# Gated cross-attention and gated feed-forward attention on one core: the first key tile's exponentials move into the ring, and the plan's steps are set anew

## The diff under test

The exponentials of all eight key tiles of a half now lie in the ring, which keeps its 7 and 10 places. `added`/`added_f` holds the running sum alone. The first addition of a half (tile 1) reads two ring places (tiles 0 and 1) and writes the sum buffer; before, it added tile 1 onto tile 0 in place. It therefore no longer waits for tile 0's `PV`, and it is now this addition, and no longer the exponential of tile 0, that waits for the `sm` of two halves earlier. The ring place of tile 0 comes free when its `PV` and the addition of tile 1 are done. Exponentials, additions and matmuls are as many as before. All steps in `AT` (places in the turn and offsets, of both phases) are replaced by other numbers, so the order on every engine differs through the whole kernel.

```diff
     def ring(self, T, e):
 
         t = T - TURN * self.first
-        return (t - t // TT - 1) * self.G + e
+        return t * self.G + e
 
     def ring_prior(self, T, e):
 
         m = self.ring(T, e) - self.NP
-        if T % TT == 0 or m < 0:
+        if m < 0:
             return None
         s, head = divmod(m, self.G)
-        return s + s // (TT - 1) + 1 + TURN * self.first, head
+        return s + TURN * self.first, head
+
+    def added_by(self, T, e):
+
+        return self.adds(T + (T % TT == 0), e)
...
-AT = (dict(p=[6.85, 18.67, 24.27, 59.8], over=16.35, held=1.78, mx0=-6.87, mxn=8.2,
...
-      dict(p=[3.46, 20.78, 34.23, 52.32], over=5.91, held=0.03, mx0=-6.14, mxn=10.85,
...
+AT = (dict(p=[-10.74, 22.42, 16.22, 61.26], over=16.42, held=1.24, mx0=-7.79, mxn=13.53,
...
+      dict(p=[0.65, 21.25, 34.78, 52.67], over=5.81, held=0.2, mx0=-6.11, mxn=10.71,
...
                 if prior:
                     r = prior[0]
-                    after += [("PV", r), ("ad", *prior) if ph.is_added(r) else ("sm", r // TT)]
-                if jt == 0:
-                    after += [("sm", h - 2)] + ([("sm", h - 1)] if h == HALVES * B else [])
...
+                    after += [("PV", r), ("ad", max(r, r // TT * TT + 1), prior[1]) if r % TT < TT - ph.APART else ("sm", r // TT)]
...
                 if ph.is_added(T):
-                    self.add(("ad", T, e), "pool", T + 0.2 * e, [("ex", T, e), ("ad", T, e - 1), ("ad", T - 1, e), ("PV", T - T % TT)])
+                    self.add(("ad", T, e), "pool", T + 0.2 * e, [("ex", T, e), ("ad", T, e - 1), ("ad", T - 1, e)] + [("sm", x) for x in (h - 2, h - 1) if jt == 1 and (x == h - 2 or h == HALVES * B)])
...
         def exp_buffer(T, e):
 
             ph = stage(T // TURN)
-            if T % TT == 0:
-                i = T // TT % 2 * ph.G + e
-                return added[:, i, :] if i < 4 else added_f[:, i - 4, :]
             i = ph.ring(T, e) % ph.NP
             return probs[:, i, :] if i < X.NP else more[:, i - X.NP, :]
+
+        def sum_buffer(h, e):
+
+            i = h % 2 * stage(h // HALVES).G + e
+            return added[:, i, :] if i < 4 else added_f[:, i - 4, :]
...
                         pool.wait_ge(probs_ok, ph.scores(T, e))
                         if T % TT == 1:
-
-                            pool.wait_ge(weighed, T)
+                            if h >= 2:
+
+                                wait_full(pool, ("sm", h - 2), *([("sm", h - 1)] if h == HALVES * B else []))
+                            first = exp_buffer(T - 1, e)
                         else:
 
                             pool.wait_ge(added_ok, ph.adds(T - 1, e))
-                        pool.tensor_tensor(onto, onto, exp_buffer(T, e), ALU.add).then_inc(added_ok, 1)
+                            first = onto
+                        pool.tensor_tensor(onto, first, exp_buffer(T, e), ALU.add).then_inc(added_ok, 1)
...
-                            if ph.is_added(last):
-                                act.wait_ge(added_ok, ph.adds(last, head))
+                            if last % TT < TT - ph.APART:
+                                act.wait_ge(added_ok, ph.added_by(last, head))
```

More of the change, by code:

```diff
@@ L105, in copied @@
         return g // 2 + 1 if e < PHASES[0].G else (g - NG * B) // 2 + 1
-AT = (dict(p=[6.85, 18.67, 24.27, 59.8], over=16.35, held=1.78, mx0=-6.87, mxn=8.2, ctx=[5.28, 7.08, 92.2], load=[-42.24, -58.52], norm=[103.6, -14.1], turned=[33.14, 28.56], vp=[18.54, 5.67], out=[-1.35, 4.59], xr=35.76, split=-93.56, off={"ad": 10.89, "ln": 13.28, "pka": -7.16, "pkl": -7.65, "s2": 5.61, "gt": -1.09, "sma": 14.32, "trl": 16.05, "l2": 5.5, "mx": -3.7, "tra": 6.67, "mxr": -8.41, "PV": 2.95, "S": 2.01, "ca": -30.7, "cd": -13.64, "ce": -10.24, "ci": -27.64, "cl": -5.67, "co": 9.11, "cx": -0.37, "cxl": 0.39, "cz": -10.82, "ev": 12.95, "ex": -11.37, "fb": 0.63, "fh": -21.51, "fi": -7.22, "fl": 9.26, "fr": -2.46, "fs": -1.74, "hs": -2.5, "hsl": -6.77, "hw": -9.79, "la": -8.55, "lb": -5.09, "mc": 1.64, "md": -31.71, "ml": -9.86, "mt": 1.52, "ol": 14.64, "op": -4.54, "ope": -6.49, "pk": -10.53, "pq": 0.15, "pqa": 0.54, "pql": 0.27, "sd": 6.07, "sm": 5.29, "st": 12.66, "tr": -7.53, "vl": 9.83, "vp": -10.78, "vpe": -9.15, "vs": -6.84, "wh": 18.41, "wl": -6.17, "wlo": -12.82, "wo": 1.7, "wr": -1.3, "ws": 14.48, "wv": 20.04, "xb": 17.46, "xl": -6.4, "xq": 3.94, "xr": 11.56}),
-      dict(p=[3.46, 20.78, 34.23, 52.32], over=5.91, held=0.03, mx0=-6.14, mxn=10.85, load=[133.81, -4.64], norm=[178.04, 25.19], turned=[-71.7, -7.43], vp=[40.5, 2.68], out=[5.82, 1.79], xr=-55.89, off={"trl": 1.28, "ad": 4.83, "tra": -4.77, "l2": 26.02, "cp": -4.87, "hsl": -0.59, "ev": 2.42, "ln": -6.2, "hs": 16.13, "sma": -11.82, "pqa": 4.0, "pkl": -9.77, "s3": -24.84, "pka": 2.89, "ssa": -16.74, "PV": -0.06, "S": 0.08, "ex": 7.98, "ga": 6.43, "ge": -3.9, "gm": -9.46, "gs": 14.88, "gt": -11.25, "hr": 3.06, "hw": -23.07, "la": -0.84, "lb": -7.41, "mc": 16.47, "md": 13.31, "ml": 26.1, "mt": -0.35, "mx": 0.93, "mxr": 15.12, "ol": -13.48, "op": 2.95, "ope": 9.99, "pk": 0.46, "pq": -1.1, "s2": 9.98, "s3p": -14.76, "sd": -9.19, "sm": -0.4, "ss": 0.01, "st": -4.68, "tr": -3.95, "vl": 20.36, "vp": 0.15, "vpe": -17.28, "vs": -13.05, "wl": 14.18, "wo": -20.86, "wv": -22.85, "xb": 7.48, "xl": 22.66, "xq": -5.51, "xr": -6.92}))
@@ new lines @@
+AT = (dict(p=[-10.74, 22.42, 16.22, 61.26], over=16.42, held=1.24, mx0=-7.79, mxn=13.53, ctx=[2.08, 2.73, 58.15], load=[-33.12, 17.86], norm=[53.39, 12.68], turned=[7.34, -3.18], vp=[4.93, 9.92], out=[0.35, 3.88], xr=-56.86, split=-42.98, off={"ad": 17.06, "ln": 12.51, "pka": -27.14, "pkl": -18.6, "s2": 5.61, "gt": -1.09, "sma": -2.44, "trl": 34.76, "l2": -13.28, "mx": 1.7, "tra": -8.08, "mxr": -7.56, "PV": 5.37, "S": 3.93, "ca": -41.62, "cd": -7.45, "ce": 0.2, "ci": -33.98, "cl": 7.32, "co": 13.15, "cx": 2.28, "cxl": 9.2, "cz": 13.22, "ev": 19.17, "ex": -4.53, "fb": -9.42, "fh": -21.55, "fi": -21.2, "fl": 10.7, "fr": -2.19, "fs": 18.57, "hs": 2.38, "hsl": -6.49, "hw": -7.76, "la": -17.74, "lb": -21.5, "mc": -0.51, "md": -23.74, "ml": -10.78, "mt": -5.45, "ol": 27.15, "op": -2.94, "ope": -14.18, "pk": -9.71, "pq": -1.35, "pqa": 8.62, "pql": 10.81, "sd": 10.49, "sm": 5.8, "st": 7.09, "tr": 7.65, "vl": 12.46, "vp": -8.65, "vpe": -22.03, "vs": -8.02, "wh": 12.78, "wl": -13.12, "wlo": 4.89, "wo": -2.88, "wr": -9.98, "ws": 1.58, "wv": 19.15, "xb": 11.7, "xl": -15.31, "xq": 1.9, "xr": 20.19}),
+      dict(p=[0.65, 21.25, 34.78, 52.67], over=5.81, held=0.2, mx0=-6.11, mxn=10.71, load=[161.88, -45.13], norm=[215.12, 17.03], turned=[-5.26, 20.08], vp=[40.87, 2.66], out=[2.65, 2.13], xr=-8.49, off={"trl": -3.07, "ad": 5.24, "tra": -1.72, "l2": 28.46, "cp": -4.87, "hsl": 12.98, "ev": 6.38, "ln": -4.6, "hs": 19.34, "sma": -23.95, "pqa": 4.4, "pkl": -2.62, "s3": -7.65, "pka": 12.84, "ssa": -10.68, "PV": 0.78, "S": 0.58, "ex": 20.28, "ga": 6.95, "ge": -4.5, "gm": -19.2, "gs": -5.89, "gt": -16.86, "hr": 2.33, "hw": -31.27, "la": 13.76, "lb": -1.01, "mc": 26.43, "md": 8.21, "ml": 18.13, "mt": -4.45, "mx": 0.17, "mxr": 21.16, "ol": -7.62, "op": 4.61, "ope": 15.08, "pk": 0.32, "pq": -1.57, "s2": -0.69, "s3p": -21.54, "sd": -6.35, "sm": -10.38, "ss": -0.35, "st": 11.9, "tr": -31.19, "vl": -3.49, "vp": 0.07, "vpe": -28.86, "vs": -3.46, "wl": 28.08, "wo": -20.03, "wv": -30.58, "xb": 13.36, "xl": 28.22, "xq": -9.51, "xr": -18.59}))
@@ L202, in attend @@
                     r = prior[0]
-                    after += [("PV", r), ("ad", *prior) if ph.is_added(r) else ("sm", r // TT)]
-                if jt == 0:
-                    after += [("sm", h - 2)] + ([("sm", h - 1)] if h == HALVES * B else [])
-                    after += [("ws", w) for w in range(4)] if T == 0 else []
-                elif ph.ffn and not prior:
+                    after += [("PV", r), ("ad", max(r, r // TT * TT + 1), prior[1]) if r % TT < TT - ph.APART else ("sm", r // TT)]
+                elif ph.ffn:
                     after += [("sm", HALVES * B - 1), ("PV", TURN * B - 1)]
+                else:
+                    after += [("ws", w) for w in range(4)]
                 self.add(("ex", T, e), "act", T - 1 + 0.2 * e, after)
                 if ph.is_added(T):
-                    self.add(("ad", T, e), "pool", T + 0.2 * e, [("ex", T, e), ("ad", T, e - 1), ("ad", T - 1, e), ("PV", T - T % TT)])
+                    self.add(("ad", T, e), "pool", T + 0.2 * e, [("ex", T, e), ("ad", T, e - 1), ("ad", T - 1, e)] + [("sm", x) for x in (h - 2, h - 1) if jt == 1 and (x == h - 2 or h == HALVES * B)])
             after = [("ex", T, G - 1), ("PV", T - 1)]
@@ L926, in _ @@
                         _, T, e = it
-                        onto = exp_buffer(T - T % TT, e)
+                        h = T // TT
+                        onto = sum_buffer(h, e)
                         pool.wait_ge(probs_ok, ph.scores(T, e))
                         if T % TT == 1:
-                            pool.wait_ge(weighed, T)
+                            if h >= 2:
```

(20 more changed lines are left out.)

## The program it belongs to

```python
# x: (8, 1024, 512), ctx: (8, 1024, 384), all float32
xn = layernorm(x)
q, k, v = xn @ Wq, ctx @ Wk, ctx @ Wv                  # 8 heads of 64
a = softmax(q @ k.T * 64 ** -0.5) @ v
x = x + tanh(g_xattn) * (a @ Wo + bo)
xn = layernorm(x)
q, k, v = heads(xn @ Wq.T + bq), heads(xn @ Wk.T + bk), heads(xn @ Wv.T + bv)   # 16 heads of 32
q = (q / norm(q) + query_embedding) * softplus(temperature)
h = softmax(q @ k.T / sqrt(32)) @ v
out = h * gates(h).sum(-1, keepdims=True)              # one shared head, 3 best of 15 routed
x = x + tanh(g_ffn) * (out @ Wp.T + bp)
```

## Where the time went without the edit

| | before |
|---|---|
| median of 3 runs | 4596.27 us |
| the runs | 4593.71, 4596.27, 4602.74 us |
| profiled execution's own time | 4595.59 us |
| its span | 4593.8 us |
| TensorE busy | 4350.3 us, 95% |
| GpSimd busy | 3338.4 us, 73% |
| VectorE busy | 2881.1 us, 63% |
| ScalarE busy | 2528.2 us, 55% |
| mean granted TensorE clock | 0.985 of full speed |

### One profiled run, no edit

The page is one execution under the profiler, slowest core; times in us unless marked ns, Lnnn a source line. Parts: engine busy times, 40 slices in busy tenths (PEclk is TensorE's granted clock), DMA queues, the critical chain, the costliest instruction groups (busy, mean ns, idle before and its releaser), DMA issues.

```text
span 4593.8 us, 67810 instructions
## 1 busy us (share of the span) xinstructions
PE 4350.3 (95%) x21568; PEld 2348.5 (51%) x21568; DVE 2881.1 (63%) x3955; ACT 2528.2 (55%) x4641; POOL 3338.4 (73%) x2667
## 2 busy tenths in 40 slices
PE   4899999999999999999999999999999999999997
PEld 3455555555555555554445444544454454544443
DVE  4455656464646464676777767676777667677661
ACT  2353535454535454546666666567557666565664
POOL 1566666767666667558888878778788879677897
PEclk7899999999999999999999999999999999999999
DMA  7476766666656666653435345354443454362532
GB/s 230 129 194 173 205 173 197 178 194 182 182 168 184 174 177 175 169 147 104 136 106 173 90 136 154 83 155 117 124 143 103 124 152 106 112 181 70 146 109 83
DMA packets 516175, 682.26 MB, mean 149 GB/s; under 512 B 42736, under 2 KB 371952, under 8 KB 506608
## 3 DMA queue, kind: packets, MB, share of 16 engines
q1 hardware_dynamic: 515824, 677.92, 52.7%
HBM read 323.57 MB, written 150.99 MB: 103 GB/s over the span
## 4 chain that ended last, share of the span: by engine, by line
PE 80%; issue 8%; ACT 4%; DVE 4%; POOL 2%; DMA 2%; SPq 0%; ACTq 0%; POOLq 0%; DVEq 0%
PE aux L957 28%; PE aux L1049 19%; PE aux L1063 18%; PE aux L1031 7%; PE aux L1075 4%; DVE nm L1404 2%; ACT probs L1247 2%; PE aux L1001 1%; POOL added_f L936 1%; PE aux L1083 1%; PE aux L977 1%; POOL added L936 1%; ACT more L1247 1%; DMA xs<-in_x 1%; DMA v_kept<-v_out 0%
## 5 line engine op out<-in xcount | busy, mean ns | idle before, releaser
L936 POOL TENSOR_TENSOR added<-added,probs 128x512 f32<-128x512 f32 x1433 | 1792.0, 1289 | 773.7 <-PE aux L1063 620.7
L1404 DVE TENSOR_REDUCE nm<-aux 128x2 f32<-128x1024 f32 x1536 | 1810.9, 1220 | 581.9 <-PE aux L1031 581.4
L1247 ACT ACTIVATE probs<-aux 128x512 f32<-128x512 f32 x2151 | 1172.3, 603 | 876.1 <-PE aux L1049 740.0
L1049 PE MATMUL aux<-stack 128*128 128x512 f32 x4096 | 1323.0, 427 | 76.5 <-ACT probs L1247 36.5
L1049 PEld LDWEIGHTS aux<-stack 128*128 128x128 f32 x4096 | 711.4, 189 | 740.7 <-issue 284.0
L1063 PE MATMUL aux<-probs,v 128*32 128x512 f32 (+1 forms) x4302 | 934.5, 610 | 4.3 <-ACT probs L1247 2.3
L936 POOL TENSOR_TENSOR added_f<-added_f,probs 128x512 f32<-128x512 f32 x537 | 672.3, 1287 | 119.6 <-PE aux L1063 73.8
L957 PE MATMUL aux<-xT_hi,wqk 128*128 128x512 f32 x1536 | 560.4, 404 | 1.0 <-ACT more L1247 0.6
L1031 PE MATMUL aux<-ck_hi,cq_hi 32*128 32x512 f32 (+1 forms) x3072 | 453.9, 483 | 53.3 <-DVE nm L1404 35.8
L1031 PEld LDWEIGHTS aux<-ck_hi,cq_hi 32*128 32x128 f32 (+1 forms) x3072 | 181.0, 185 | 512.4 <-issue 511.0
L957 PE MATMUL aux<-wvo,parts 128*128 128x512 f32 x1536 | 400.2, 403 | 10.6 <-issue 10.2
(11 more groups left out here) (132 smaller groups left out, 4387.4 us busy)
## 6 DMA issues: line engine op xcount, KB each, us to landing
wqk<-w_split SPq DMA_DIRECT2D x256, 256.0 KB, 3.8
wvo<-w_split SPq DMA_DIRECT2D x64, 1024.0 KB, 7.2
parts<-h_kept SPq DMA_DIRECT2D x128, 512.0 KB, 3.9
stack<-cq_hi SPq DMA_DIRECT2D x128, 256.0 KB, 5.2
stack<-ck_hi SPq DMA_DIRECT2D x128, 256.0 KB, 5.5
v_kept<-v_out SPq DMA_DIRECT2D x128, 256.0 KB, 2.3
v<-v_kept SPq DMA_DIRECT2D x64, 512.0 KB, 4.4
h_kept<-h_hi SPq DMA_DIRECT2D x128, 256.0 KB, 2.8
```

Source lines behind the costliest of these rows:

```text
L936: pool.tensor_tensor(onto, onto, exp_buffer(T, e), ALU.add).then_inc(added_ok, 1)
L1049: ins = pe.matmul(out, stack[:, g % 2, e * ph.SLOTS + ks, jt * P:(jt + 1) * P], stack[:, g % 2, e * ph.SLOTS + qs, n * HALF:(n + 1) * HALF ...
L1247: act.activation(exp_buffer(T, e), aux[:, o.bank["S", T, e], :], ACT.Exp, scale=ph.SCALE).then_inc(probs_ok, 1)
L1404: dve.tensor_reduce(nm[:, half, first:first + 2 * TT - t:TT], aux[:, b:b + 2, :], axis=AX.X, op=ALU.max, negate=True).then_inc(emptied["dv ...
```

## Measured

Change in run time: -0.15%.

The changed kernel takes 4588.5 us (median of 20 runs, 4579.9 to 4601.9); the kernel before, timed 20 times in all, takes 4594.0 us (4589.0 to 4602.7). The ratio is 0.9985 with a 95% interval of 0.9978 to 0.9992: 5.5 us faster, 0.12% by the medians, a real difference and a very small one.

The account below looks back on a forecast made before the run. The prediction took TensorE to bound the kernel, with 121 us idle in the feed-forward stretch. Freed additions and the tighter ring together give back 12 us: 4596 - 12 = 4584 us, range 4548 to 4620 us.

Parts of the forecast that it names:

- TensorE is the bound, and only idle time in the feed-forward phase can be filled: Feed-forward, 2100 to 4500 us: TensorE busy 2278.9 of 2400 us, so 121 us idle that the change could fill.
- The estimate: Feed-forward phase: freed additions and tighter ring together give back a tenth of TensorE's idle 121 us, 12 us.
- GpSimd's first addition no longer waits for the weighted sum: Feed-forward phase: 169.5 us of GpSimd waits go; they count where late additions hold ring places, ScalarE waiting 44.1 us.
- The tighter ring works against it: Ring of ten takes 32 exponentials per half, not 28; ScalarE runs less far ahead, its waits on GpSimd may grow.
- The prediction's rival: Tighter ring doubles ScalarE's 44 us of waits, half reaches TensorE: about 4618 us; slower by over 0.2% had chance 0.28.
- In the cross-attention the change brings next to nothing: Cross-attention, 150 to 2100 us: TensorE has only 14 us idle in 1950, so freer GpSimd brings next to nothing.
- The first 150 us stay as they are: Start of the kernel: the first 150 us, with 83 us of TensorE idle, stay about as they are.
- The sum: Whole kernel: 4596 - 12 = 4584 us.
- the 0.2% band: Whole kernel: time within 0.2% of the kernel before, chance 0.24; faster by more had 0.48, slower by more 0.28.
- the one that the prediction said no row prices: Whole kernel: the new steps reorder everything, and no row prices this; no size of its own was given.

## Review

### Why the prediction was nearly right in time, and what it missed

The main cause of the outcome: the new structure, which costs time by itself, gains in the feed-forward phase once that phase's steps are set anew for it, and what is left after both is small. Starting at 4594 us, the new structure (all exponentials in the ring, the first addition freed) with every old step takes 4645 us (+51). Setting the feed-forward steps anew for it brings that to 4580 us (-66). The new cross-attention steps then add 9 us, and the changed kernel stands at 4588.5. (These are medians of runs on several chips. By the ratios to the kernel before, each on its own chip, the three terms are +0.0105, -0.0135 and +0.0015, that is +48, -62 and +7 us; the last is at the edge of the noise.) Neither part alone is an improvement: with all the new steps and the old structure the kernel takes 4627 us. That number holds a cost of the cross-attention steps as well, as the old structure takes 4630 us with those alone; the new feed-forward steps changed only 3 us there. The profiles say the same of the phase: what follows the cross-attention's last weighted sum took 2554 us in the kernel before and 2549 and 2554 us on the old structure with old and new feed-forward steps, 2597 and 2589 us on the new structure with old ones, and 2528 and 2523 us with both new. The old structure with nothing but new feed-forward steps wasn't run.

**TensorE is the bound, and only idle time in the feed-forward phase can be filled.** Right on where the gain lies. Its idle time there went from 121.1 to 109.6 us. The estimate had been a tenth of it, 12 us, and the profile shows 11.5 us; that size had no ground in the rows and agrees by luck. TensorE's busy time over the span, meanwhile, rose by 6.9 us for the same matmuls, which the sum did not have, and its idle time in the first 150 us fell by 11.1.

**GpSimd's first addition no longer waits for the weighted sum, 169.5 us of such waits in that phase.** Right in kind: those waits are gone. But GpSimd waited for exponentials 306.4 us afterwards where it had waited 105.0 (45.9 + 25.2 + 24.6 + 9.3), so what was freed is slack in the order and no time of GpSimd. How much the new order uses it was shown with the wait put back and nothing else changed: 4803.5 us, 215 us over the changed kernel.

**The tighter ring works against it, and would show as ScalarE waiting on GpSimd.** The structure did cost time, but not through those waits. The prediction's rival doubled them from 44 us and came to 4618 us. With the new structure and the old steps the kernel took 4645 us, yet the same waits were 29.4 us. What grew in the feed-forward phase were TensorE's waits of the scores for exponentials, from 49.9 to 58.7 us, and for the maxima's reduction, from 3.5 to 17.5, and its busy time over the span, by 26 us for the same matmuls; the phase took 2597 us there and not 2554. The order is planned with the ring's dependencies, so a shortage may move items without such a wait. Which of the moved items cost what isn't shown; nor is it shown how much of the 51 us is the ring's size and how much an order whose steps were set for other dependencies. The only two runs that differ in the storage at one order, both with the first addition waiting for the weighted sum again (4803.5 and 4775.6 us), give 28 us for the roomier old storage.

**In the cross-attention the change brings next to nothing.** This step missed, as far as it was taken for the whole change: TensorE was busy for 1936 of 1950 us there, so it could gain little, but with new steps it could lose. The weighted sums of that phase end by 2055 us in the changed kernel's profile, its fastest run, and by 2040 before. With the old cross-attention steps put back, new structure and feed-forward steps kept, the kernel took 4579.5 us; with the new ones it is about 7 us slower, at the edge of the noise. With the old feed-forward steps they cost 34 us on the old structure, well clear of noise, and 11 on the new one, not clear of it. Why isn't settled. One mechanism is seen in the traces of the new structure: the norm statistics stand ahead of the maxima's reduction in VectorE's order, and when the load of `x` lands late, TensorE's scores stop behind both. The changed kernel shows it too, in its chain of waits around 950 us (start, us, what), where the scores waited 4.4 us:

```profile
948.40 10.41 DMA xs<-in_x
958.81 0.02 issue
958.83 2.48 DVE st L1347 x4
...
961.91 1.14 DVE nm L1408
963.05 0.04 issue
963.10 3.78 PE aux L1058 x8
...
977.17 2.09 PE aux L1058 x8
```

On the new structure with the old cross-attention steps no wait of the scores for that reduction is longer than 0.2 us between 150 and 1900 us. These waits came to 7.6 us in the changed kernel, to 25.0 in a run of the new structure with new cross-attention and old feed-forward steps, and to only 0.4 on the old structure, where the steps cost most; so they are no account of the 34 us.

**The first 150 us stay as they are.** Wrong, with no gain to be seen from it: TensorE's idle time there fell from 83.5 to 72.4 us, and the cross-attention still ended later. On the old structure the same shorter start stood in a kernel that took 34 us more.

**The sum.** 12 us were predicted and 5.5 measured; the ratio, 0.9985, lies within the 0.2% band to which the prediction gave 0.24, and not in the band below it that it held most likely, with 0.48. Its base of 4596 us was the median of three runs, that of 20 is 4594. The mis-sized term is the one that the prediction said no row prices: the new steps. They are no small remainder but, in the feed-forward phase, the largest effect in the change, -62 us in one phase and +7 in the other by the ratios, against +48 for the structure. The small total of the forecast came from netting effects that were each thought small, where the outcome is the small difference of large ones.

### What to carry to other kernels

A kernel whose instruction order is planned for its dependencies can't be judged part by part: time a new buffer scheme with the old plan and with the new, since here the first said +51 us and the second -39. A loss in a planned order need not appear as a wait on the engine that frees the buffers (51 us came here with 29.4 us of such waits and not 44.1); compare how far the work has come at fixed times. When two phases get new plan settings, time each phase's settings by itself, since keeping the old ones for the cross-attention was worth about 7 us more here, at the edge of the noise.

### What the runs showed of the hardware

A late load costs twice. In the run of the new structure with new cross-attention steps and old feed-forward steps, TensorE's scores waited 5.5 us near 725 us, and its mean granted clock read 0.89 and 0.76 of full speed in two successive windows of 10 us, at 1.00 on both sides; as the clock has the two levels 1.2 and 2.4 GHz, those are mixtures of them. In the changed kernel's chain above, eight scores' matmuls right behind such a wait took 3.78 us; eight of the same line 14 us later, at a clock of 1.00, took 2.09. The Trainium skill ("TensorE: Matmul & The Clock Gate", section "What's actually happening") says that the clock is gated by how busy the array has been; the trace agrees, with clock 0.50 from 70 to 90 us of the kernel before, where TensorE was busy for 3.4 of 20 us.

How long one load takes differs between two executions of the same order of matmuls. The 1 MB load of `x` near 715 us took 11.5 us in that run and 6.5 us in the changed kernel's profile, though the two have the same order on TensorE there; the scores waited 5.5 us behind it in the first and 0.4 in the second. The five times of that kernel spread from 4638.9 to 4671.1 us, the widest spread of all; that loads make this spread isn't shown. The Trainium skill ("DMA: Bandwidth & Descriptors", section "Issuing engines are not separate DMA queues") says that all transfers run on the same 16 DMA engines and interleave; in the window with the wait those engines read fully busy (share 1.04).

Busy time of TensorE is no constant of the work. The same 21568 matmuls read as 4347.1 us busy in the kernel of 4579.5 us, 4376.7 in the one of 4645.4 and 4438.8 in the one of 4803.5 (mean granted clock 0.982, 0.981 and 0.971, so a part of it may be matmuls at the lower clock). The Trainium skill ("Perfetto Trace Analysis", section "Identifying the Most-Contended Engine") warns that matmul busy time is a poor measure of nearness to the limit; these runs agree, as 92 us between the first and the last of them stand under "busy" and are no further work.
